# VectorE's one-input operations rewritten as two-input forms in an eight-core layer of feed-forward, attention and feed-forward

## The edit

The instructions of VectorE that read one tensor from SBUF and write SBUF are written in forms that read two tensors. Negation and the addition of epsilon become `tensor_tensor` with tiles of constants, which VectorE sets at the start; normalizing becomes `scalar_tensor_tensor`, (x - mean) * rstd, with rstd as a broadcast second tensor; the scaling of the softmax rows becomes `tensor_tensor` with a broadcast second input; and the copy (with the rounding to fp32r) becomes the maximum of the source with itself. The order of each engine's work stays as it is. One `tensor_scalar` at the start (`one_minus_mu`) is kept.

```diff
--- before.py
+++ after.py
@@ -91,6 +91,7 @@
         one_minus_mu = sb("one_minus_mu", [P, 2, N])
         bo_all = sb("bo_all", [P, C])
         minus_half = sb("minus_half", [P, T])
+        minus_one, eps_all = sb("minus_one", [P, T]), sb("eps_all", [P, T])
         blank = sb("blank", [P, P])
         raw, WH, WL = {}, {}, {}
         for w in ("fk", "fr", "fv", "k", "o"):
@@ -156,6 +157,7 @@
         x_in = [signal(f"x_in{b}", 16) for b in range(2 * B)]
         x_stored = signal("x_stored", 16)
         halves_set, blank_set, mu_made = signal("halves_set"), signal("blank_set"), signal("mu_made")
+        ones_set = signal("ones_set")
         w_high_made = {w: signal(f"w_high_made_{w}") for w in WH}
         w_low_made = {w: signal(f"w_low_made_{w}") for w in WH}
 
@@ -668,13 +670,14 @@
                 for t in range(T):
                     dve.bn_aggr(mean_var[n, b][:, t, :], stats_of[n, b][:, t, :]).then_inc(moment[n].sem, 1)
                 dve.wait_ge(*moment[n].at(b))
-                dve.tensor_scalar(neg_mean[n, b][:, :], mean_var[n, b][:, :, 0], -1.0, None, ALU.mult)
-                dve.tensor_scalar(var[n, b][:, :], mean_var[n, b][:, :, 1], EPS, None, ALU.add).then_inc(var_made[n].sem, 1)
+                dve.tensor_tensor(neg_mean[n, b][:, :], mean_var[n, b][:, :, 0], minus_one[:, :], ALU.mult)
+                dve.tensor_tensor(var[n, b][:, :], mean_var[n, b][:, :, 1], eps_all[:, :], ALU.add).then_inc(var_made[n].sem, 1)
 
             def normalize(n, b, z, h, made):
                 for t in TILES[h]:
-                    dve.tensor_scalar(z[:, t, :], res[b][:, t, :], neg_mean[n, b][:, t:t + 1], rstd[n, b][:, t:t + 1],
-                                      ALU.add, ALU.mult).then_inc(made.sem, 1)
+                    dve.scalar_tensor_tensor(out=z[:, t, :], in0=res[b][:, t, :], scalar=mean_var[n, b][:, t, 0:1],
+                                             in1=rstd[n, b][:, t:t + 1].to_broadcast([P, C]),
+                                             op0=ALU.subtract, op1=ALU.mult).then_inc(made.sem, 1)
 
             def normalize_f(q, h):
 
@@ -749,8 +752,8 @@
                 dve.wait_ge(*prob_made.at(b))
                 dve.reciprocal(inv_sum[:, :], row_sum[:, :]).then_inc(inv_made.sem, 1)
                 dve.wait_ge(*inv_made.at(b))
-                dve.tensor_scalar(spread[:, :, :], prob[:, :].unsqueeze(1).to_broadcast([H, GROUP, H]), inv_sum[:, 0:1], None,
-                                  ALU.mult).then_inc(spread_made.sem, 1)
+                dve.tensor_tensor(spread[:, :, :], prob[:, :].unsqueeze(1).to_broadcast([H, GROUP, H]),
+                                  inv_sum[:, :].unsqueeze(1).to_broadcast([H, GROUP, H]), ALU.mult).then_inc(spread_made.sem, 1)
 
             def make_kron(b):
 
@@ -775,7 +778,7 @@
                 done.then_inc(heads_t_made.sem, 1)
 
             def copy(out, src):
-                return dve.tensor_copy(out, src)
+                return dve.tensor_tensor(out, src, src, ALU.max)
 
             def heads_low(b):
                 dve.wait_ge(*shared_at(heads_t_h_made, HEADS_HIGH_BY, b))
@@ -789,7 +792,10 @@
                 ps = PSUM["o", b][0]
                 dve.tensor_tensor(res[b][:, half, :], tok(ps)[:, half, :], res[b][:, half, :], ALU.add).then_inc(x2_made.sem, 1)
 
+            dve.memset(minus_one[:, :], -1.0).then_inc(ones_set.sem, 1)
+            dve.memset(eps_all[:, :], EPS).then_inc(ones_set.sem, 1)
             dve.memset(minus_half[:, :], -0.5).then_inc(halves_set.sem, 1)
+            dve.wait_ge(ones_set.sem, 2)
             stats("1", 0, 0); stats("1", 0, 1); one_less_mu(); moments("1", 0); stats("1", 1, 0); split_low("fk")
             stats("1", 1, 1); normalize_f(0, 1); moments("1", 1); stats("1", 2, 0); split_low("fr"); mix_prev(0, "k", 0)
             mix_prev(0, "k", 1); normalize_f(1, 0); normalize_f(1, 1); mix_prev(0, "r", 0); mix_prev(0, "r", 1)
```

## The computation

```python
def _layernorm(x, axis=-1, eps=1e-05):
    m = jnp.mean(x, axis=axis, keepdims=True)
    v = jnp.var(x, axis=axis, keepdims=True)
    return (x - m) / jnp.sqrt(v + eps)
...
def ffn(x, W_r, W_k, W_v, mu_r, mu_k):
    x_prev = jnp.concatenate([jnp.zeros((B, 1, C), x.dtype), x[:, :-1, :]], axis=1)
    xr = mu_r * x + (1.0 - mu_r) * x_prev
    xk = mu_k * x + (1.0 - mu_k) * x_prev
    r = jax.nn.sigmoid(jnp.einsum('btc,dc->btd', xr, W_r))
    k_act = jnp.square(jax.nn.relu(jnp.einsum('btc,dc->btd', xk, W_k)))
    return r * jnp.einsum('btc,dc->btd', k_act, W_v)
...
def attn(x, Wq, Wk, Wv, Wo, bo):          # q, k, v: (N, HEADS, S, HEAD_DIM)
    energy = jnp.einsum('nahd,nbhd->nab', q, k)
    attention = jax.nn.softmax(energy / np.sqrt(HEAD_DIM), axis=2)
    out = jnp.einsum('nab,nbsd->nasd', attention, v)
    return out.reshape(N, S, HID) @ Wo + bo
...
x = x + 0.5 * ffn(_layernorm(x), ...)
x = x + attn(_layernorm(x), ...)
x = x + 0.5 * ffn(_layernorm(x), ...)
```

## Where the time went without the edit

| | |
|---|---|
| measured time, median of 3 runs | 170.02 us |
| span of the profiled execution, slowest core (core 7) | 169.8 us |
| spans of the 8 cores | 164.7 to 169.8 us |
| busy, share of the span: TensorE | 145.7 us, 86% |
| VectorE (DVE) | 137.0 us, 81% |
| ScalarE (ACT) | 97.6 us, 57% |
| GpSimd (POOL) | 85.5 us, 50% |
| chain that ended last: TensorE, VectorE, issue | 56%, 18%, 11% |
| of it, `spread` on VectorE (L752); `z_f` (L676) | 4%; 3% |

### Its profile

The page is one execution under the profiler, slowest core; times in us unless marked ns, Lnnn a source line. Parts: engine busy times, 40 slices in busy tenths (PEclk is TensorE's granted clock), DMA queues, the critical chain, the costliest instruction groups (busy, mean ns, idle before and its releaser), DMA issues.

```text
span 169.8 us, 3560 instructions; the slowest of 8 cores (164.7 to 169.8 us)
## 1 busy us (share of the span) xinstructions
PE 145.7 (86%) x1016; PEld 133.9 (79%) x1016; DVE 137.0 (81%) x289; ACT 97.6 (57%) x162; POOL 85.5 (50%) x62
## 2 busy tenths in 40 slices
PE   6618777939999889999999994999988998999980
PEld 6608666829998779999998974999978997889970
DVE  0459999999599963995689899777889788979974
ACT  3127649970886875631086880379751559767820
POOL 0026929942399799745053397040791206807350
PEclk9985899995999999999999999999999999999998
DMA  4799200000000000000000000000120000000225
GB/s 144 165 335 268 80 0 6 0 0 0 4 0 0 4 0 4 0 4 0 2 0 4 2 0 0 4 0 0 55 73 1 2 4 0 0 0 4 86 99 185
DMA packets 5825, 6.52 MB, mean 38 GB/s; under 512 B 560, under 2 KB 4912, under 8 KB 5808
## 3 DMA queue, kind: packets, MB, share of 16 engines
q1 hardware_dynamic: 5248, 5.90, 11.1%
q10 hardware_dynamic: 560, 0.40, 0.9%
HBM read 4.20 MB, written 2.10 MB: 37 GB/s over the span
## 4 chain that ended last, share of the span: by engine, by line
PE 56%; DVE 18%; issue 11%; DMA 6%; ACT 3%; POOL 1%; SPq 1%; DVEq 0%; ACTq 0%; POOLq 0%
PE ps_d L382 6%; DMA w_fv<-in_f_wv 6%; PE ps_b L312 6%; PE ps_d L326 6%; PE ps_a L312 5%; PE ps_b L320 5%; PE ps_c L312 5%; PE ps_c L320 4%; PE ps_a L320 4%; DVE spread L752 4%; PE ps_b L446 3%; DVE z_f L676 3%; DVE z_a L676 2%; PE ps_b L289 2%; DVE gate L710 2%
## 5 line engine op out<-in xcount | busy, mean ns | idle before, releaser
L256 POOL TENSOR_TENSOR res<-res,gate 128x512 f32<-128x512 f32 x9 | 13.2, 1471 | 18.3 <-DVE gate L710 18.3
L834 POOL TENSOR_TENSOR rstd<-var,minus_half 128x4 f32<-128x4 f32 x8 | 8.5, 1067 | 26.6 <-DVE var L672 26.6
L676 DVE TENSOR_SCALAR z_f<-res,neg_mean,rstd 128x256 f32<-128x256 f32 x22 | 17.9, 861 | 0.8 <-POOL rstd L834 0.7
L663 DVE BATCH_NORM_STATS2 stats<-res 128x6 f32<-128x256 f32 x32 | 11.8, 414 | 5.7 <-DMA res<-in_x 5.0
L843 POOL TENSOR_TENSOR res<-res,bo_all 128x1024 f32<-128x1024 f32 x4 | 9.9, 2484 | 7.2 <-DVE z_a L676 4.6
L231 POOL TENSOR_TENSOR mix0k_l<-mix0k,mix0k_h 128x1024 fp32r<-128x1024 f32 x4 | 9.6, 2410 | 7.1 <-ACT mix0k_h L543 7.1
L382 PE MATMUL ps_d<-z_a 128*128 128x256 f32 (+1 forms) x64 | 11.2, 328 | 0.1
L289 PE MATMUL ps_a<-constants,z_f 128*128 128x128 f32 x32 | 6.5, 317 | 5.5 <-ACT z_f L507 4.1
L238 POOL TENSOR_TENSOR act_l<-act_k,act_h 128x1024 fp32r<-128x1024 f32 x4 | 11.2, 2792 | 0.0
L382 PEld LDWEIGHTS ps_d<-z_a 128*128 128x128 f32 x64 | 10.0, 191 | 1.1 <-issue 0.3
L570 ACT ACTIVATE gate<-ps_a 128x1024 f32<-128x1024 f32 x5 | 5.1, 1027 | 9.8 <-PE ps_a L320 9.8
(11 more groups left out here) (205 smaller groups left out, 531.0 us busy)
## 6 DMA issues: line engine op xcount, KB each, us to landing
res<-in_x SPq DMA_DIRECT2D x7, 256.0 KB, 8.6
out<-res SPq DMA_DIRECT2D x7, 256.0 KB, 2.2
res<-in_x ACTq DMA_DIRECT2D x1, 256.0 KB, 3.6
w_fk<-in_f_wk SPq DMA_DIRECT2D x1, 256.0 KB, 5.9
w_fr<-in_f_wr SPq DMA_DIRECT2D x1, 256.0 KB, 9.6
w_fv<-in_f_wv SPq DMA_DIRECT2D x1, 256.0 KB, 9.8
w_k<-in_wk SPq DMA_DIRECT2D x1, 256.0 KB, 8.0
wq_d<-in_wq SPq DMA_DIRECT2D x1, 256.0 KB, 8.4
```

What stands on the lines that cost most here:

```text
L256: eng.tensor_tensor(stream, stream, gate[q % 2][:, part, :], ALU.add).then_inc(added[ADD_BY[2 * q + h]].sem, 1)
L663: dve.bn_stats(stats_of[n, b][:, t, :], res[b][:, t, :]).then_inc(stat[n].sem, 1)
L676: dve.tensor_scalar(z[:, t, :], res[b][:, t, :], neg_mean[n, b][:, t:t + 1], rstd[n, b][:, t:t + 1], ALU.add, ALU.mult).then_inc(made.sem, 1)
L834: pool.tensor_tensor(rstd[n, b][:, :], var[n, b][:, :], minus_half[:, :], ALU.pow).then_inc(rstd_made[n].sem, 1)
```

## Timing with the edit

The edit cost 3.3% of the run time.

The changed kernel takes 176.25 us (175.40 to 176.64), the kernel before beside it 170.29 us: a ratio of 1.033, 95% interval 1.026 to 1.039. It is 6.0 us slower by the medians (5.6 us by the ratio), outside the predicted range and well above the predicted 170.6 us. Ratios here compare only fast runs, those in which neither half of the chip lags behind the other at a lower clock, and two times further down are medians of such runs alone: 175.07 us for the copy put back (174.37 us over all four runs) and 172.24 us for only the copy changed (173.02 us over all ten).

A forecast was written before the change was run, and what follows sets the result against it. It took TensorE to carry most of the chain (56% of the span; VectorE 18%), with standstills staying. Adding 0.5 + 0.3 - 0.2, plus 0.6 us on 170.0, it predicted 170.6 us, range 168.6 to 172.6.

The forecast's parts named there:

- Two-input forms do not escape GpSimd: VectorE beside GpSimd in SBUF: standstills stay, in the spread (2.12 us) and the normalized tiles (up to 2499 ns) alike.
- the case in which the forms stand still less, near 164.5 us: Three spreads lose some 1.8 us each on the chain, ending near 164.5 us; faster by over 2% had chance 0.10.
- The copy, 0.53 us longer each: Three 1024-column copies go from 0.69 to about 1.22 us; the second, at 99.86 us, is on the chain.
- The third copy absorbed: The third of the 1024-column copies has about 0.53 us of slack, as much as it grows.
- A normalized tile 0.03 us longer: Each of 30 tiles goes from 396 to 425 ns at the fastest: 0.9 us on VectorE, perhaps a third counting.
- The sum of the lengths, 0.6 us: Whole kernel: 0.5 + 0.3 - 0.2 us for slack elsewhere, so plus 0.6 us on 170.0.
- The slower case that it named, near 173.5 us: GpSimd, held off longer by longer copies, shifts later low parts, near 173.5 us; slower by over 2% had chance 0.09.

The follow-up runs named there:

- the first set of blank products: The changed kernel with 12, 6 and 10 blank TensorE products added in its three idle times: 174.98 us, ratio 1.024 to the kernel before.

## Review

### Why the prediction was wrong

The prediction was 170.6 us, and the kernel takes 176.25 us, 3.3% more than before. The main cause is this: in the changed kernel VectorE's copy of the heads of batch 1 starts 0.13 to 0.15 us behind a GpSimd instruction that reads two tensors from SBUF, on all 8 cores. It stands still for 2.1 us (3.33 us instead of 1.23 us), TensorE is idle meanwhile, and behind that idle time TensorE's granted clock falls to its lower level on 6 of 8 cores. With one memset of GpSimd of 0.3 us that lets the copy go first, and eight small blank products that keep TensorE busy in two of its waits for the softmax rows, the kernel with all its two-input forms took 171.16 us, 0.45% (0.1% to 0.8%) over the kernel before. By the medians 5.1 of the 6.0 us came back.

The rest is not the whole price of the forms, since those two measures also take away losses that the kernel before has: there four cores stand still at this copy, and one and three cores lose the clock in the two stages behind it. Compared like with like, core by core in the profiled executions, the forms' own length comes to some 1.4 us.

Point by point:

- **"Two-input forms do not escape GpSimd": right.** The spread took 2.12 us before and 2.19 us after, and the longest normalized tile 2.50 us before and 2.63 us after. So the case in which the forms stand still less, near 164.5 us, did not come. The prediction read this from a residual sum that was a two-input form already and stood still for 0.6 us. The Trainium skill, "SBUF — State Buffer", section "Who interferes with whom", says the same: "A DVE instruction with two SBUF inputs contends with a GpSimd instruction that reads SBUF". The trace agrees: behind GpSimd's low part the copy with two inputs took 3.33 us instead of 1.23 us.
- **The copy, 0.53 us longer each: right.** It went from 0.69 to 1.23 us where nothing holds it up, and with the copy alone changed the stretch from the spread of batch 1 to the end of the copy grew by the same 0.53 us (18.34 to 18.87 us) on cores where it goes first.
- **The third copy absorbed: nearly right.** With the copy alone changed, the stretch from the spread of batch 3 to the last instruction grew by 0.13 us, from 39.72 to 39.85 us.
- **A normalized tile 0.03 us longer: too small.** It is 0.07 us (410 to 480 ns at the median). The price was taken from a sum of two tensors, at 425 ns, not from an instruction with a tile, a per-partition scalar and a broadcast column.
- **The sum of the lengths, 0.6 us: too small, it is 1.4 us.** Between cores on which the copy goes first and the clock stays up, the kernel with the memset and the blank products is longer than the kernel before by 0.4 us between VectorE's second gate instruction (at 43 to 48 us) and the spread of batch 0, by 0.4 us from the spread of batch 1 to the end of the copy, by 0.1 us from there to the spread of batch 3 and by 0.5 us behind it, together 1.4 us. The first of these the prediction did not have: four normalized tiles that overlap a GpSimd instruction took 3.53 us in place of 3.19 us, and the spread behind them 2.08 us in place of 2.01 us.
- **The step that failed: the sum was made on the chain of one core, with standstills and clock held fixed.** The rows were those of the slowest core, where the cast already stood still (2.93 us). They were taken to hold for all. In the kernel before, the cast and GpSimd's low part start within 0.02 us of each other, and on 4 of 8 cores the cast went first, took 0.69 us, and saved 2.3 us (18.3 us against 20.6 us from the spread of batch 1 to the end of the cast). The changed kernel lost that on every core, which alone raises the mean span by 1.1 us.
- **The clock was not in the sum at all.** The prediction priced the copy's delay at 0.5 us and saw TensorE waiting, but not what may follow such a wait. On the four cores that had it before, TensorE was idle for 1.4 us ahead of the copy's products and 1.0 us ahead of those of the spread, with 1.2 us of products between, and the lower clock followed on one of them. In the changed kernel it was idle for 1.8 and 1.1 us, and the lower clock followed on 6 of 8. Where no idle time stood ahead of the copy's products, it followed on none of 27 cores in four kernels. Each fall there costs 1.6 to 3.0 us between the spreads of batches 2 and 3 (22.9 us become 24.5 to 25.9 us), and a fall in the next stage 1.4 to 1.6 us more. Between the slowest core before and the slowest after, both of which stand still at this copy and which are level at 82 us, this makes 3.0 + 1.4 = 4.4 of 5.2 us.
- **The slower case that it named, near 173.5 us, went another way.** It had GpSimd held off by the longer copies. In the changed kernel GpSimd's low part kept its 2.40 us and the copy was held off.
- **The two are chained, not added.** Mending only the order of copy and low part gave back 3.9 us, since it took away the idle time and with it the first fall of the clock (22.9 us on all 8 cores). Keeping only the clock up, with 14 blank products, gave back 2.95 us. Together they gave 5.1 us. Against the kernel before on the same chip these are 3.8, 2.6 and 4.8 us.

Over all cores of the two profiled executions the mean span grew by 4.3 us: 1.1 us for the four cores more that stand still, 1.4 us for the clock between the spreads of batches 2 and 3, some 1.3 us for the forms' own length, and 0.4 us ahead of the second gate, where the cores of one kernel differ by up to 4 us. The cause of this last part is open. The falls of the clock behind the spread of batch 3 add nothing, as three cores have one before and after.

The Trainium skill, "TensorE: Matmul & The Clock Gate", section "Part 1: The HAM clock gate (the "warmup" mystery)", says that TensorE's clock is halved by idleness and released by activity. The traces agree: products 0.12 us apart before the idle time come 0.21 us apart behind it, and with blank products in the idle times the granted clock stayed at 1.00 from 80 to 150 us on all 8 cores.

The first explanation after the result, that the longer copy causes the fall, did not hold as the main one. With the copy put back and the other forms kept, the kernel still took 175.07 us, the cast 0.14 us late on all 8 cores and the clock down on 4, though TensorE's first idle time there, 1.25 us, was shorter than the 1.4 us of the kernel before. So the length of the idle time alone does not say on which cores the clock falls, and what else does is open. With only the copy changed, the kernel took 172.24 us, 0.8% over before, and the copy went first on 7 of 8 cores. It is the normalization, the negation and their neighbours that shift the start. Which of them is not settled. The trace points to the negation for the norm of batch 2: VectorE is idle for 0.46 us ahead of the one-input form and not ahead of the two-input form, so that GpSimd's next instructions start 0.35 to 0.45 us earlier and VectorE's copy only 0.20 us. It was not tried alone.

### What to carry to other kernels

Where VectorE and GpSimd start within 0.2 us of each other in SBUF, look at that pair on all cores before costing a change. Here a shift of 0.15 us decided who stands still for most of the other's instruction, and the page of one core shows only one of the two outcomes. A mend that also removes losses of the old kernel hides part of the price of the change, so compare stage by stage, like core with like core. When a change lengthens a wait of TensorE that is already over a microsecond, price the lower clock in the next stage, not only the wait. A short instruction on the less urgent engine is a cheap way to settle a tie.

### What the runs showed of the hardware that was not expected

- Who comes first is settled more finely than the trace shows. In the kernel before, with both starts at 97.01 us VectorE's cast took 0.69 us, with both at 99.86 us on another core it took 2.93 us, and with the cast at 98.29 us and GpSimd at 98.30 us it took 2.96 us.
- A `tensor_scalar` of 256 columns took 396 ns at the fastest, with about 0.32 us from one to the next, little less than the 425 ns of a sum of two tensors, yet it stands still beside GpSimd (up to 2.50 us) like the cast does. Its two-input form, `scalar_tensor_tensor` with a broadcast column, takes 480 ns, while the gate's `scalar_tensor_tensor` of the same 256 columns, with one input from PSUM, takes 416 ns. Why is open.
- Behind two short idle times with 1.2 us of products between them the clock fell on some cores and not on others of the same program (1 of 4 at 1.4 and 1.0 us, 4 of 8 at 1.25 and 1.1 us, 6 of 8 at 1.8 and 1.1 us), so the span of a core moves in steps of about 1.5 us.
- A product of 128x128 f32 weights with 128 columns of f32 is recorded as two instructions and takes 0.22 us at the full clock, which made the first set of blank products twice too long.
